# One-core decoder kernel: constants and weights kept across the phases, loaded a phase early, and a re-ordered expert phase

## The chip, the cores and the metric

The kernel runs on one core of a Trainium2 chip. The metric is the device time of one execution in microseconds; three runs of the kernel before gave 1529.31, 1551.59 and 1555.51 us (median 1551.59). All times inside an execution come from one profiled execution of 1545.51 us, whose span is 1543.7 us.

## The reference

Six layers follow one another on x of shape (16, 100, 256), each followed by a residual sum and a layer norm:

```python
x = _layernorm(x + _L0_attn_ref(x, ...))      # 16 heads, relative positions
x = _layernorm(x + _L0_xattn_ref(x, ctx, ...))  # 8 heads over 361 context rows of 192
x = _layernorm(x + _L0_ffn_ref(x, ...))       # low-rank 256 -> 64 -> 1024 -> 64 -> 256, gelu
x = _layernorm(x + _L1_attn_ref(x, ...))      # 16 heads, alibi bias
x = _layernorm(x + _L1_xattn_ref(x, ctx, mask, ...))
x = _layernorm(x + _L1_ffn_ref(x, ...))       # mixture of experts
# the last one:
logits = xt @ router_w.T + router_b           # xt: 1600 tokens, 8 experts
probs = softmax(logits); top 2 of 8, weights renormalised
out = sum over the two chosen experts of weight * (silu(xt @ w_up.T) @ w_down.T)
out = out + silu(xt @ shared_up.T) @ shared_down.T
```

## The kernel before, in words

There is one function for each layer, called a phase here: `relative_self`, `cross`, `lowrank_ffn`, `alibi_self`, `masked_cross`, `experts`. Each opens its own SBUF and PSUM buffers and semaphores, runs one block with an instruction list for each of the five engines, and ends with `clear`, which resets the semaphores behind a barrier of all engines. Only x stays in SBUF from one phase to the next. Inside a phase, tables by step (`STEPS1`, `beside1` and their like) put the projections of a later batch row beside the attention of the present one. SyncE (SP) issues the big transfers, the stacking of key and query pieces through DRAM above all, in an order written out by hand.

Because nothing else outlives a phase, every phase begins with loads: the 128x128 identity `ident` for PE transposes, `neghalf` for the power of the layer norm, and the packed weights of the phase. PE, DVE, ACT and POOL wait for them on `const_in` and `w_in`. The last phase has three more things to load: `consts5` (the router's weights and the routing's constants), `marks5`, and nine times two pieces of 512 KB of expert weights (`raw`, the up projection, in a ring of three buffers; `wd`, the down projection, all nine resident). Expert 0 is the shared one.

**The expert phase.** PE first transposes the 16 batch rows in 8 pairs (line 2399) and computes the router's logits (line 2418). DVE then chooses two experts for each token, counts, and makes for each of 32 blocks of 128 places a table of the tokens to fetch (`take`) and where to put the result (`put`): the generator `routing`, advanced a few steps at a time between other DVE work (`advance`). ACT takes the exponential of the logits (line 2568), PE counts earlier tokens (`count_earlier`, line 2478) and inverts the placement by matmul with one-hot matrices `at_lane` and `at_block` (`invert`, line 2485). `ITEMS` is the list of work: `FRONT` shared units (200 tokens each through the shared expert), then the 32 routed blocks, then the rest of the 8 shared units. For item i PE issues: turn(i+2) (transposes the tokens), up(i+1), down(i), turn_hidden(i+1). `invert` stands in iteration FRONT-2, ahead of the turn of the first routed block.

Each up weight is split in a high and a low half (`split`): ACT copies `raw` to `up_hi` (line 2537), POOL subtracts into `up_lo` (line 2585), 128x1024 each; a `raw` buffer is reloaded when its low half is made.

For the routed blocks POOL issues two indirect DMAs each: gather(j) fetches the 128 tokens of block j from `mid` in DRAM into `xg` (a ring of 4, line 2592), scatter(j) stores the result `y` (a ring of 3) to `m_rows` in DRAM (line 2597). POOL runs its list strictly in order: after 4 splits and gathers 0 to 2, for each j a split (while there are any), gather(j+3), scatter(j); scatter(j) waits for the copy of block j's result by DVE (`finish`, line 2778).

After the last scatter SP reads the rows back (line 2525), DVE adds the two weighted expert rows to x and takes the statistics (`combine`, lines 2783 to 2788, about 1.6 us for a batch row), POOL makes the inverse deviation, ACT normalises, SP stores. The first combines stand in the last three items, the others behind the loop.

## Time and profile before

| | us |
|---|---|
| runs | 1529.31, 1551.59, 1555.51 (median 1551.59) |
| the profiled execution | 1545.51 |
| its span | 1543.7 |
| phases, by the span | 0 to 247, 247 to 599, 599 to 692, 692 to 898, 898 to 1256, 1256 to 1543.7 |
| busy: PE, DVE, ACT, POOL | 1279.7, 805.9, 553.0, 536.2 |

The page names PE as busy for 83% of the span, but busy shares are means over six phases with different limits. What matters for an edit at a phase's start is which wait ends last there; what matters for the 32 routed blocks is the distance from one block to the next, and what PE waits for in between. Times in a timeline row are the start from the span's beginning and the duration, both in us.

### The profile page before, as it was taken

To read this page: it belongs to the slowest core of one execution; us is meant where nothing else is said; L and a number is where in the kernel's file an instruction comes from. 1 tells how busy PE (TensorE), PEld (TensorE's weight loads), DVE (VectorE), ACT (ScalarE), POOL (GpSimd) and SP (SyncE) were. 2 spreads that over 40 slices of the span, in tenths; PEclk is the share of its full clock that TensorE was granted. 3 is DMA by queue.
4 is the path that set the end of the run, shared out by engine and by line. 5 is a ranking of instruction groups with operands and counts; after the bars stand their busy time and mean duration, and the time that the engine had idled before them with its cause. 6 is when DMAs were issued, how large, how long until landed. Compare 5 with 4: busy or idle time off the path is not lost. (4 is left out here: it accounts for less than half of the span.)

```text
span 1543.7 us, 28500 instructions
## 1 busy us (share of the span) xinstructions
PE 1279.7 (83%) x11025; PEld 885.6 (57%) x11025; DVE 805.9 (52%) x1824; ACT 553.0 (36%) x1071; POOL 536.2 (35%) x702
## 2 busy tenths in 40 slices
PE   6999994797989896963899856999999958778893
PEld 4766762465656574532566633666666648566672
DVE  3576684565545463551455553656666626423336
ACT  3343431343324333531333323555555523222222
POOL 4343453342323222131555521333233211344435
PEclk8587565899879797766898977999999977889996
DMA  5422101553333421004332126534444231211114
GB/s 168 127 82 74 49 1 63 169 159 113 111 107 110 124 83 40 0 4 135 97 93 69 34 87 158 147 112 138 120 130 121 67 124 60 84 56 55 48 32 128
DMA packets 93462, 141.97 MB, mean 92 GB/s; under 512 B 11207, under 2 KB 73870, under 8 KB 92818
## 3 DMA queue, kind: packets, MB, share of 16 engines
q1 hardware_dynamic: 85474, 127.76, 28.5%
q0 software_dynamic: 3072, 7.48, 1.5%
q10 hardware_dynamic: 4784, 4.91, 1.1%
q8 instruction: 90, 1.47, 0.4%
q14 instruction: 42, 0.34, 0.1%
HBM read 100.83 MB, written 40.01 MB: 91 GB/s over the span
## 5 line engine op out<-in xcount | busy, mean ns | idle before, releaser
L2212 DVE TENSOR_REDUCE c_shift<-c_pa 100x1 f32<-100x361 f32 x256 | 133.6, 529 | 73.4 <-PE c_pa L1937 70.8
L2143 ACT ACTIVATE c_pT<-c_pb,c_colbias 128x400 f32<-128x400 f32 (+1 forms) x192 | 113.8, 593 | 93.6 <-PE c_pb L1949 93.2
L2164 POOL TENSOR_TENSOR c_dshift<-c_ident,c_shift 100x400 bf16<-100x400 f32 x64 | 54.5, 852 | 124.6 <-DVE c_shift L2212 124.6
L1009 DVE TENSOR_REDUCE c_shift<-c_pa 100x1 f32<-100x361 f32 x128 | 66.6, 526 | 55.3 <-PE c_pa L718 54.9
L1937 PE MATMUL c_pa<-c_kstack,c_qstack 97*100 97x361 bf16 x256 | 85.3, 339 | 11.8 <-DMA c_qstack<-c_qp 11.7
L387 POOL TENSOR_TENSOR s_dshift<-s_ident,s_shift 100x400 bf16<-100x400 f32 x64 | 55.1, 861 | 106.4 <-DVE s_shift L481 106.4
L936 ACT ACTIVATE c_pT<-c_pb 128x400 f32<-128x400 f32 (+1 forms) x96 | 48.3, 503 | 93.7 <-PE c_pb L731 93.4
L1659 POOL TENSOR_TENSOR s_dshift<-s_ident,s_shift 100x400 bf16<-100x400 f32 x64 | 54.5, 854 | 73.9 <-DVE s_shift L1715 73.4
L1963 PE MATMUL c_po<-c_pT,c_vx 128*32 128x100 f32 (+1 forms) x1536 | 72.3, 261 | 0.0
L1949 PEld LDWEIGHTS c_pb<-c_qstack,c_kstack 96*128 96x128 bf16 (+1 forms) x768 | 59.8, 109 | 17.4 <-issue 1.5
L1642 ACT ACTIVATE s_pT<-s_pb 100x400 f32<-100x400 f32 x64 | 32.2, 503 | 104.2 <-PE s_pb L1513 104.1
L1715 DVE TENSOR_REDUCE s_shift<-s_pa 100x4 f32<-100x400 f32 x64 | 36.7, 574 | 61.8 <-PE s_pa L1500 60.7
L370 ACT ACTIVATE s_pT<-s_s 100x400 f32<-100x400 f32 x64 | 34.3, 537 | 94.6 <-DVE s_s L487 85.2
L1946 PE MATMUL c_pb<-c_dshift,c_negones 100*128 100x400 bf16 (+1 forms) x192 | 67.6, 352 | 0.0
L1949 PE MATMUL c_pb<-c_qstack,c_kstack 96*128 96x100 bf16 (+1 forms) x768 | 66.9, 209 | 0.0
L2597 POOL DMA_INDIRECT m_rows<-m_y,m_put x32 | 32.5, 1015 | 95.0 <-DVE m_y L2778 92.2
L685 PE MATMUL c_pk<-c_cT,c_packed 96*128 96x361 f32 x128 | 56.1, 574 | 11.1 <-DVE c_cT L1065 8.7
L2541 ACT ACTIVATE m_xp_hi<-m_tp 128x256 fp32r<-128x256 f32 (+1 forms) x40 | 16.3, 407 | 131.6 <-PE m_tp L2410 99.4
L718 PE MATMUL c_pa<-c_kstack,c_qstack 96*100 96x361 bf16 x128 | 44.4, 349 | 20.9 <-issue 20.3
L2469 PE MATMUL m_dn<-m_wd,m_hT 128*128 x256 | 61.3, 382 | 0.0
L190 PE MATMUL s_pk<-s_qstack,s_wstack 99*100 99x64 bf16 x400 | 55.3, 305 | 5.0 <-DMA s_qstack<-s_qp 4.2
L2778 DVE COPY m_y<-m_dn 128x256 f32<-128x256 f32 x32 | 13.6, 424 | 85.7 <-PE m_dn L2469 85.7
(345 smaller groups left out, 3371.6 us busy)
## 6 DMA issues: line engine op xcount, KB each, us to landing
c_kstack<-c_kp SPq DMA_DIRECT2D x192, 181.0 KB, 3.3
c_kp<-c_kpieces SPq DMA_DIRECT2D x32, 543.0 KB, 4.3
s_qstack<-s_qp SPq DMA_DIRECT2D x48, 200.0 KB, 3.9
s_kstack<-s_kp SPq DMA_DIRECT2D x48, 200.0 KB, 3.8
c_qstack<-c_qp SPq DMA_DIRECT2D x48, 200.0 KB, 3.7
s_qp<-s_qpieces SPq DMA_DIRECT2D x8, 600.0 KB, 3.4
s_kp<-s_kpieces SPq DMA_DIRECT2D x8, 600.0 KB, 5.0
c_qp<-c_qpieces SPq DMA_DIRECT2D x8, 600.0 KB, 4.9
```

The lines of the kernel that those rows point to most:

```text
L190: last = mm(p[0:T, 64 * (i - i0):64 * (i - i0) + 64], wstack[:, REL0 - i:REL0 - i + T], queries_at(g, i), start=True, stop=True)
L387: nc.gpsimd.tensor_tensor(dshift[:, u % 4, :].rearrange("p (h t) -> p h t", h=4), i3, m, ALU.mult).then_inc(dshift_made, 1)
L685: last = mm(p[:, 0:S], w["wk1"][:, k, i * 128:(i + 1) * 128], cT[:, b % 2, k, :], start=(k == 0), stop=(k == 1))
L1009: v.tensor_reduce(shift[:, b % 2, h:h + 1], bank_of(("head", b, h))[0:T, 0:S], AX, ALU.max).then_inc(done["pa"], 1)
L1659: nc.gpsimd.tensor_tensor(dshift[:, d % 4, :].rearrange("p (h t) -> p h t", h=4), i3, m, ALU.mult).then_inc(dshift_made, 1)
L1937: mm(p[0:T, 0:S], qstack[0:97, b // G % 2, h, b % G * T:(b % G + 1) * T], kstack[0:97, b % 3, h, 0:S], start=True, stop=True).then_inc(sig ...
L1946: mm(p[0:J, 0:GT], negones[:, 0:J], dshift[:, d % 4, :], start=True, stop=True)
L1949: last = mm(p[0:J, u * T:(u + 1) * T], kstack[0:96, b % 3, h, j0:j0 + J], qstack[0:96, b // G % 2, h, b % G * T:(b % G + 1) * T], start=Fa ...
L1963: last = mm(p[32 * u:32 * u + 32, hg * T:(hg + 1) * T], vx[0:J, b % 2, j, 32 * h:32 * h + 32], pT[0:J, d % 3, j, u * T:(u + 1) * T], start ...
L2143: fn(pT[0:J, u % 3, j, :], bank_of(what)[0:J, 0:GT], ACT.Exp, bias=colbias[0:J, j, b:b + 1], scale=0.25).then_inc(done["pb"], 1)
L2212: v.tensor_reduce(shift[:, b % 2, h:h + 1], bank_of(("head", b, h))[0:T, 0:S], AX, ALU.max).then_inc(done["pa"], 1)
L2469: last = mm(p[:, 0:D], hT[:, i % 2, f * 128:(f + 1) * 128], wd[:, bass.ds(held[i], 1), f * D:(f + 1) * D].rearrange("p e d -> p (e d)"), s ...
```

## The change

A class `Kept` opens at the kernel's start the buffers that every phase uses: x, ident, neghalf, the constants of the last phase, three bias rows, and two weight buffers, `odd` and `even`. The phases read weights from them in turn, and each phase loads the next one's weights from the SP queue behind its own transfers. The down weights of all experts and the first two up weights are loaded during `masked_cross`, one 512 KB piece for each of eleven batch rows.

```diff
+class Kept:
+        self.x = sb("x", [T, B, D])
+        self.ident, self.neghalf = sb("ident", [128, 128]), sb("neghalf", [128, 4])
+        self.consts, self.marks = ...
+        self.b2, self.bv3, self.bo3 = ...
+        self.odd = sb("odd", [128, packed_size(PACKED1)])
+        self.even = sb("even", [128, packed_size(PACKED2)])
...
 # relative_self, SP, in the loop over g
+                    if g == 1:
+                        sync.dma_start(keep.odd[:], a["packed1"]).then_inc(later_in, 16)
+                        sync.dma_start(keep.consts[:], a["consts5"]).then_inc(later_in, 16)
+                        sync.dma_start(keep.marks[:], a["marks5"]).then_inc(later_in, 16)
+                    if g == 2:
+                        for row, name in ((keep.b2, "b2"), (keep.bv3, "bv3"), (keep.bo3, "bo3")):
+                            sync.dma_start(row[:], a[name].partition_broadcast(T)).then_inc(later_in, 16)
+                sync.wait_ge(later_in, 96)
...
 # cross: the three loads at the start go (masked_cross and the others likewise)
-                act.dma_start(packed[:], a["packed1"]).then_inc(w_in, 16)
-                act.dma_start(ident[:], a["ident"]).then_inc(const_in, 16)
-                act.dma_start(neghalf[:], a["neghalf"]).then_inc(const_in, 16)
-                act.wait_ge(w_in, 16)
+                    if b == G:
+                        sync.dma_start(keep.even[:], a["packed2"]).then_inc(later_in, 16)
...
 # lowrank_ffn
-                pe.wait_ge(const_in, 48)
                 turn(0)
-                pe.wait_ge(w_in, 16)
+                sync.dma_start(keep.odd[:, 0:packed_size(PACKED3)], a["packed3"]).then_inc(later_in, 16)
...
 # alibi_self
+                    if g == 1:
+                        sync.dma_start(keep.even[:, 0:packed_size(PACKED4)], a["packed4"]).then_inc(later_in, 16)
...
 # masked_cross, SP, at the end of the loop over b
+                    if 3 <= b < 3 + NE:
+                        sync.dma_start(wd[:, b - 3, :], a["experts"][b - 3][:, C * F:]).then_inc(down_in[b - 3], 16)
+                    if 12 <= b < 14:
+                        sync.dma_start(keep.odd[:, (b - 12) * C * F:(b - 11) * C * F], a["experts"][b - 12][:, 0:C * F]).then_inc(raw_in[b - 12], 16)
...
-FRONT = 5
+FRONT = 4
+RING = 8
+EARLY = 6
+COMBINE = {-3: range(0, 3), -2: range(3, 6), -1: range(6, 10)}
...
 # experts, PE
-                pe.wait_ge(ident_in, 16)
                 pair(("pair", 0), 0)
-                pe.wait_ge(const_in, 48)
...
 # experts, ACT
-                split(0)
+                for e in range(5):
+                    split(e)
                 high_x(0)
+                act.wait_ge(logit_made, 1)
+                fn(comb[:, 2]..., comb[:, 1]..., ACT.Exp).then_inc(exp_made, 1)
                 high_x(1)
                 hidden(0)
-                act.wait_ge(logit_made, 1)
-                fn(comb[:, 2]..., comb[:, 1]..., ACT.Exp).then_inc(exp_made, 1)
...
-                    if i < E:
-                        split(i + 1)
+                    for e in range(5 + 2 * i, min(7 + 2 * i, NE)):
+                        split(e)
...
 # experts, POOL
-                    if j >= 4:
-                        wait_full(pool, ("turn", FRONT + j - 4))
+                    if j >= RING:
+                        wait_full(pool, ("turn", FRONT + j - RING))
-                early = FRONT - 1
-                for e in range(early):
+                for e in range(NE):
                     split(e)
-                for j in range(3):
+                for j in range(EARLY):
                     gather(j)
                 for j in range(BLOCKS):
-                    if early + j < NE:
-                        split(early + j)
-                    if j + 3 < BLOCKS:
-                        gather(j + 3)
+                    if j + EARLY < BLOCKS:
+                        gather(j + EARLY)
                     scatter(j)
...
 # experts, DVE: 32 one-hot instructions become 4
-                    for m in range(2 * B):
-                        ins = v.tensor_scalar(at_lane[:, m, :], column, place[:, 2, m:m + 1], None, ALU.is_equal)
+                    for m in range(0, 2 * B, B // 2):
+                        ins = v.tensor_tensor(at_lane[:, m:m + B // 2, :], column.unsqueeze(1).broadcast_to([T, B // 2, 128]),
+                                              lane[:, m:m + B // 2].unsqueeze(2).broadcast_to([T, B // 2, 128]), ALU.is_equal)
...
-                    if i >= NITEMS - 3:
-                        for b in range(3 * (i - NITEMS + 3) - 1, 3 * (i - NITEMS + 3) + 2):
-                            if b >= 0:
-                                combine(b)
-                for b in range(8, B):
+                    for b in COMBINE.get(i - NITEMS, ()):
+                        combine(b)
+                for b in range(10, B):
                     combine(b)
```

The order of ACT's instructions at the start of the expert phase, before (`m_up_hi` is a split, `m_xp_hi` the copy of transposed tokens, `m_hT` the silu of a shared unit, `m_comb` the exponential):

```order
L2559 DMA m_ident<-in_ident 128x128
L2560 DMA m_consts<-in_consts 128x206
L2561 DMA m_marks<-in_marks 128x328
L2562 DMA m_neghalf<-in_neghalf 128x4
L2537 ACTIVATE m_up_hi<-m_raw 128x1024
L2541 ACTIVATE m_xp_hi<-m_tp 128x400 x2
L2548 ACT_TABLE_LOAD
L2548 ACTIVATE m_hT<-m_up 128x400 x2
L2568 ACT_TABLE_LOAD
L2568 ACTIVATE m_comb<-m_comb 100x128
L2541 ACTIVATE m_xp_hi<-m_tp 128x400
L2537 ACTIVATE m_up_hi<-m_raw 128x1024
```

The same place with the change:

```order
L2541 ACTIVATE m_up_hi<-keep_odd 128x1024 x2
L2541 ACTIVATE m_up_hi<-m_raw 128x1024 x3
L2545 ACTIVATE m_xp_hi<-m_tp 128x400
L2567 ACTIVATE m_comb<-m_comb 100x128
L2545 ACTIVATE m_xp_hi<-m_tp 128x400
L2552 ACT_TABLE_LOAD
L2552 ACTIVATE m_hT<-m_up 128x400 x2
L2545 ACTIVATE m_xp_hi<-m_tp 128x400
L2541 ACTIVATE m_up_hi<-m_raw 128x1024 x2
```

The exponential now stands ahead of the first silu, with no table load before it, the four loads are gone, and five splits stand ahead of everything.

POOL's order in the expert phase before, from its first instruction (`m_up_lo` is a split, `m_xg` a gather, `m_rows` a scatter):

```order
L2585 TENSOR_TENSOR m_up_lo<-m_raw,m_up_hi 128x1024 x4
L2592 DMA m_xg<-mid,m_take 128x256 x3
L2585 TENSOR_TENSOR m_up_lo<-m_raw,m_up_hi 128x1024
L2592 DMA m_xg<-mid,m_take 128x256
L2597 DMA m_rows<-m_y,m_put 3200x256
L2585 TENSOR_TENSOR m_up_lo<-m_raw,m_up_hi 128x1024
L2592 DMA m_xg<-mid,m_take 128x256
L2597 DMA m_rows<-m_y,m_put 3200x256
```

The same place with the change:

```order
L2586 TENSOR_TENSOR m_up_lo<-keep_odd,m_up_hi 128x1024 x2
L2586 TENSOR_TENSOR m_up_lo<-m_raw,m_up_hi 128x1024 x7
L2593 DMA m_xg<-mid,m_take 128x256 x7
L2598 DMA m_rows<-m_y,m_put 3200x256
L2593 DMA m_xg<-mid,m_take 128x256
L2598 DMA m_rows<-m_y,m_put 3200x256
```

All nine splits now stand ahead of the gathers, and seven gathers instead of four ahead of the first scatter.

## Rows read from the trace of the kernel before

**Rows 1.** Start of phases 2 to 5, timeline: start, duration, instruction, [idle before <-releaser].

```profile
254.34 0.88 DVE L1035 BATCH_NORM_STATS2 c_cbn<-c_cx 128x6 f32<-128x192 f32 x3 [6.34 <-DMA c_cx<-in_ctx]
...
599.99 0.36 SPq L1235 DMA_DIRECT2D f_ident<-in_ident  x1
...
606.38 1.60 PE L1176 MATMUL f_turn<-f_ident,x_all 100*128 100x100 f32 x8 [9.81 <-DMA f_b<-in_b]
...
693.02 3.51 POOL L1684 MEMSET s_v<- 100x4096 f32 x1 [1.19 <-POOLq L51]
...
699.36 1.59 PE L1473 MATMUL s_pk<-s_ident,x_all 100*128 100x100 f32 x8 [13.17 <-DMA s_neghalf<-in_neghalf]
...
902.02 10.72 DVE L2256 MEMSET c_qstack<- 1x12800 bf16 x1 [2.72 <-issue]
```

**Rows 2.** DMA issues: instruction, count, KB each, median us to landing.

```profile
m_wd<-in_experts SPq DMA_DIRECT2D x9, 512.0 KB, 5.0
```

**Rows 3.** Start of the expert phase, timeline.

```profile
1257.07 0.06 DVE L2800 MEMSET m_chosen<- 100x4 uint32 x1 [2.92 <-PEq L51]
...
1266.68 0.93 PE L2399 MATMUL m_tp<-m_ident,x_all 100*128 100x100 f32 x4 [3.88 <-DMA m_neghalf<-in_neghalf]
```

**Rows 4.** Routing beside the shared units in front, timeline.

```profile
1291.03 0.29 DVE L2642 TENSOR_REDUCE m_top<-m_comb 100x16 f32<-100x128 f32 x1 [6.69 <-ACT m_comb L2568]
...
1296.98 0.26 PE L2476 MATMUL m_ht<-m_chosen,m_marks 100*100 100x136 bf16 x1 [1.66 <-DVE m_chosen L2667]
...
1300.01 2.30 DVE L2692 TENSOR_TENSOR m_small<-m_small 100x8 f32<-100x8 f32 x1
...
1314.43 1.37 DVE L2719 TENSOR_SCALAR m_at_lane<-m_marks,m_place 100x128 bf16<-100x128 bf16 x8
...
1319.32 1.10 PE L2485 MATMUL m_ht<-m_at_block,m_at_lane 100*128 100x64 bf16 x32
...
1325.22 0.66 PE L2410 MATMUL m_tp<-m_ident,m_xg 128*128 128x128 f32 x2 [4.80 <-DMA m_xg<-mid,m_take]
```

**Rows 5.** DVE groups, window 1282 to 1320: busy us, mean ns, idle before.

```profile
L2719 DVE TENSOR_SCALAR m_at_lane<-m_marks,m_place 100x128 bf16<-100x128 bf16 x32 | 7.3, 302 | 0.0
...
L2716 DVE TENSOR_TENSOR m_at_block<-m_at_block,m_consts 100x1024 bf16<-100x1024 bf16 x1 | 1.2, 1226 | 0.0
...
L2688 DVE TENSOR_TENSOR m_wide<-m_consts,m_small 100x64 f32<-100x64 f32 x1 | 0.2, 216 | 0.0
```

**Rows 6.** PE's waits, window 1342 to 1496: us in total, times, longest.

```profile
PE m_tp L2410 <- DMA m_xg<-mid,m_take: 23.0, 19, 6.3
```

**Rows 7.** Routed blocks, timeline: hidden transposes of two blocks, first and second-last result copied.

```profile
1342.37 0.60 PE L2452 MATMUL m_ht<-m_ident,m_hid 128*128 128x128 f32 x4
...
1342.57 0.42 DVE L2778 COPY m_y<-m_dn 128x256 f32<-128x256 f32 x1 [2.29 <-PE m_dn L2469]
...
1346.17 0.60 PE L2452 MATMUL m_ht<-m_ident,m_hid 128*128 128x128 f32 x4
...
1495.73 0.42 DVE L2778 COPY m_y<-m_dn 128x256 f32<-128x256 f32 x1 [2.04 <-PE m_dn L2469]
```

**Rows 8.** Stretch 1375 to 1495: us, busy PE, PEld, DVE, ACT, POOL, PEclk, DMA, GB/s.

```profile
1375.00:1495.00 120.00, 104.16 (x502) 81.42 (x501) 38.55 (x75) 24.64 (x50) 47.90 (x49) 1.00 0.16 50
```

**Rows 9.** End of the expert phase, timeline: last finish of items 37 and 38, stores, last normalise.

```profile
1507.43 0.42 DVE L2774 TENSOR_TENSOR x_all<-m_dn,x_all 100x256 f32<-100x256 f32 x1 [1.30 <-PE m_dn L2463]
...
1513.55 0.42 DVE L2774 TENSOR_TENSOR x_all<-m_dn,x_all 100x256 f32<-100x256 f32 x1 [1.30 <-PE m_dn L2463]
...
1519.49 19.62 SPq L2528 DMA_DIRECT2D out<-x_all  x13
...
1538.20 0.60 ACT L2557 ACTIVATE x_all<-x_all,m_shifted,m_rstd 100x256 f32<-100x256 f32 x1 [0.70 <-POOL m_shifted L2623]
```

**Rows 10.** SP's waits over the span: us in total, times, longest (line 2039 is in masked_cross).

```profile
SPq L2039 <- POOL c_kpieces L2177: 98.7, 13, 10.5
```

**Rows 11.** PE's waits, window 920 to 1256 (in masked_cross): us in total, times, longest.

```profile
PE c_pa L1937 <- DMA c_qstack<-c_qp: 11.7, 1, 11.7
```

More of the change, by code:

```diff
@@ L589, in sem @@
             return sems[-1]
-        packed = sb("packed", [128, sum(size(shape) for _, _, shape in PACKED1)])
-        w, at = {}, 0
+        packed, w, at = keep.odd, {}, 0
         for name, parts, shape in PACKED1:
@@ L1118, with lowrank_ffn @@
 LAG2 = 3
-def lowrank_ffn(nc, a, x):
+def lowrank_ffn(nc, a, keep):
+    x, ident, neghalf, b2 = keep.x, keep.ident, keep.neghalf, keep.b2
     with ExitStack() as ctx:
@@ L1131, in sem @@
             return sems[-1]
-        packed = sb("packed", [128, sum(size(shape) for _, _, shape in PACKED2)])
-        w, at = {}, 0
+        packed, w, at = keep.even, {}, 0
         for name, parts, shape in PACKED2:
@@ L1397, in sem @@
             return sems[-1]
-        packed = sb("packed", [128, sum(size(shape) for _, _, shape in PACKED3)])
+        packed = keep.odd
         wqkv = packed[:, 0:C * 3 * D].rearrange("p (c n) -> p c n", c=C)
@@ L1827, in sem @@
             return sems[-1]
-        packed = sb("packed", [128, sum(size(shape) for _, _, shape in PACKED4)])
-        w, at = {}, 0
+        packed, w, at = keep.even, {}, 0
         for name, parts, shape in PACKED4:
@@ L2295, in expert_for, with experts @@
     return 0 if kind == "shared" else min(n, E - 1) + 1
-def experts(nc, a, x, mid, out):
+def experts(nc, a, keep, mid, out, wd, down_in, raw_in):
+    x, ident, neghalf, consts, marks = keep.x, keep.ident, keep.neghalf, keep.consts, keep.marks
     with ExitStack() as ctx:
@@ L2345, in experts @@
         done = {r: sem(f"{r}_done") for r in depth}
-        ident_in, const_in = sem("ident_in"), sem("const_in")
-        raw_in, down_in = [sem(f"raw_in{i}") for i in range(3)], [sem(f"down_in{i}") for i in range(NE)]
         half_hi, half_lo = sem("half_hi"), sem("half_lo")
@@ L2350, in experts @@
         logit_made, exp_made, chosen_made, places_made, words_made, tables_made = (sem(n) for n in ("logit_made", "exp_made", "chosen_made", "places_made", "words_made", "tables_made"))
-        taken, put_out = [sem(f"taken{i}") for i in range(4)], [sem(f"put_out{i}") for i in range(3)]
+        taken, put_out = [sem(f"taken{i}") for i in range(RING)], [sem(f"put_out{i}") for i in range(3)]
         rows_in = [sem(f"rows_in{i}") for i in range(NP)]
@@ L2369, in done_of, with slot_of @@
             return done[fills[key][0]]
+        def slot_of(e):
+            return e if e < 2 else 2 + (e - 2) % 3
         def width(i):
@@ L2708, in assign @@
                     yield
-                    then(v.tensor_copy(place[:, 1:3], place_i[:, 1:3]))
+                    v.tensor_copy(lane[:], place_i[:, 2])
+                    then(v.tensor_copy(place[:, 1], place_i[:, 1]))
                     yield
@@ L2924 @@
     mid = nc.dram_tensor("mid", (B, T, D), F32).ap()
-    with nc.sbuf_tensor("x_all", [T, B, D], F32) as x:
-        relative_self(nc, aps, x)
-        cross(nc, aps, x)
-        lowrank_ffn(nc, aps, x)
-        alibi_self(nc, aps, x)
-        masked_cross(nc, aps, x, mid)
-        experts(nc, aps, x, mid, out)
+    with ExitStack() as ctx:
+        keep = Kept(nc, ctx)
+        relative_self(nc, aps, keep)
+        cross(nc, aps, keep)
+        lowrank_ffn(nc, aps, keep)
+        alibi_self(nc, aps, keep)
+        wd = ctx.enter_context(nc.sbuf_tensor("wd", [128, NE, FC * D], F32))
+        down_in, raw_in = ([ctx.enter_context(nc.semaphore(f"{name}_in{i}")) for i in range(n)] for name, n in (("down", NE), ("raw", 5)))
+        masked_cross(nc, aps, keep, mid, wd, down_in, raw_in)
+        experts(nc, aps, keep, mid, out, wd, down_in, raw_in)
     r = run_bass_kernel_spmd(nc, [arrays], core_ids=[0])
```

118 lines of the change are left out of this document (47 added, 71 removed).

## The prediction

> **What bounds the kernel now.** I read the windows by phase first, then the timeline around each start of a phase, then the waits of PE in the expert phase, and last the order of the instructions on POOL and ACT there.
>
> At the start of a phase the reader is to see PE idle until a load has landed, though the other engines were free long before. lowrank_ffn's first instruction is issued at 599.99, PE's first matmul starts at 606.38; alibi_self begins at 693.02, PE at 699.36 [rows 1]. The expert phase begins at 1257.07 and its second pair of transposes, held by the last of four small loads, starts at 1266.68 [rows 3]. masked_cross differs: there DVE fills a row of 12800 elements on one partition for 10.72 us, from 902.02 to 912.74 [rows 1], and all that follows on DVE waits for that, whatever the loads do.
>
> In the routed blocks the reader is to see one wait come back: PE waits 19 times, 23.0 us, for a gather [rows 6]. The order on POOL explains it: gather(j+3) stands ahead of scatter(j), so gather(j+4) is issued only when block j's result has been copied and its scatter issued; the next turn PE can reach by then is that of block j+4 itself. From the first result to the thirty-first it takes 1495.73 - 1342.57 = 153.2 us for 30 blocks, 5.11 each, while two blocks without such a wait lie 1346.17 - 1342.37 = 3.80 apart [rows 7].
>
> **The starts of phases.** Each sum here is the wait of the first instruction, taken down to the start of the phase.
> cross: DVE idles 6.34 us for the context rows [rows 1], which stay a load at the start. They travel beside 1 MB of packed weights and the identity, which go. The nearest row for a landing is 5.0 us for 512 KB [rows 2], which would leave a gain of 1.3; the ends are 0 (the other loads never slowed them) and 6.34 (they land at once). The context rows are about half of 512 KB, so I stay near the row and take 2.0.
> lowrank_ffn: 606.38 - 600.05 = 6.3 us. Its weights are already there, and the chain behind PE's first transposes moves as a whole. alibi_self: 699.36 - 693.05 = 6.3 us; of its loads the bias table alone is left, which PE needs only after all projections of the first group.
> masked_cross: 0, because the fill hides the loads; were the fill gone, the loads would have been worth what they are elsewhere, about 6.
> Sum 14.6 us.
>
> **The loads that move** cost nothing in this sum. Four packed weights and the constants stand on SP behind the transfers of a step. Eleven pieces of 512 KB stand in masked_cross, one for each batch row; SP waits there for POOL 98.7 us in 13 waits, 7.6 each [rows 10], and a piece lands in 5.0 [rows 2]. PE waits once in that phase for a transfer, in its ramp, before any of the pieces [rows 11]. That cover gone, each would cost up to its 5.0.
>
> **The start of the expert phase.** The first pair can start at 1257.1 and takes 0.93, so the second starts at 1258.0 instead of 1266.68: 8.7 us [rows 3]. ACT's five splits and POOL's first ones lie beside the router, where ACT and POOL have nothing else to do; without that cover ACT would reach the first unit later.
>
> **Routing with four units in front.** The exponential no longer waits behind the first shared unit; DVE's idle time of 6.69 us for it goes [rows 4]. But the next step, PE's count of earlier tokens, stands behind down(0), and waited 1.66 for DVE [rows 4]. So it comes 8.7 + 1.66 earlier, at 1286.6, ends by 1287.6, and from there routing is DVE's. Before, DVE took from about 1298.0 (count done) to 1315.8 (one-hot matrix done), 17.8 us [rows 4]. Two things change in it. The one-hot matrix cost 7.3 us in 32 instructions; its 4 new ones have 1024 elements each, as L2716 at 1.23 [rows 5], so 4.9: 2.4 less. The ends are 7.3 (128 elements still cost what an instruction of 128 costs) and 2.5 (half of 4.9, were such an instruction twice as fast); I take 4.9, since L2716 has as many elements, of the same type, and a broadcast operand like them. Against it, two splits now follow each other on POOL just then. One op of DVE with 8 elements took 2.30 us beside a split, where its neighbour with 64 took 0.22 [rows 4, 5]: 2.1 us lost to one split. I take both at their full 2.4, so 4.8 in place of 2.1: 2.7 more. The Trainium skill ("SBUF — State Buffer", section "Who interferes with whom") has the rule for it: a VectorE instruction with two SBUF inputs contends with a GpSimd instruction that reads SBUF, and the loser blocks completely; by it the sum stays as it is if each split meets such an instruction, and is 2.4 or 4.8 better where a split meets only reductions or reads of PSUM.
> So the matrix is ready at 1287.6 + 17.8 - 2.4 + 2.7 = 1305.7. PE has by then run out of shared units and waits. From the inversion to the first routed turn it took 1325.22 - 1319.32 = 5.9 [rows 4]; two results of the last unit that DVE must finish first add about 1. First routed turn: 1312.5 instead of 1325.22, 12.7 earlier, the 8.7 included.
>
> **The routed blocks.** From the first turn to the first result the list is the same, 1342.57 - 1325.22 = 17.35. Then gathers run six blocks ahead, and the wait goes. What is late next is PE itself: 3.80 for a block [rows 7], at a granted clock of 1.00, the level of 2.4 GHz [rows 8]. POOL is busy 47.90 of 120 us [rows 8], DVE and ACT less, so none of them takes over. A few short pauses for reading the table of experts bring me to 3.85. 30 x (5.11 - 3.85) = 37.7 us. The splits that stood between gathers in the first blocks are out of the way too; that is in the 5.11.
>
> **The tail** gets longer: a fourth shared unit stands behind the routed blocks. From the thirty-first result to the last finish of the first unit there it is 1507.43 - 1495.73 = 11.7; the next unit follows 6.1 later (1513.55) [rows 9]. Then three combines of 1.6 (13 stores in 19.62 us [rows 9]), the next unit, three more, the last unit and ten combines: 11.7 + 6.1 + 4.8 + 1.3 + 4.8 + 0.9 + 16 = 45.6, and 7 to the end of the span (1543.7, against a last normalise at 1538.20 and a last combine some 1.4 ahead). 52.6 against 48.0 before: 4.6 lost.
>
> **Sum.** 14.6 + 12.7 + 37.7 - 4.6 = 60.4 us. From the span 1543.7 that gives 1483, from the execution's 1545.51 about 1485. The median shown is 6 above that execution, the lowest run 16 below. I write 1487.
>
> **Rivals.**
> 1. *The blocks stay slower than 3.8.* Pauses that the gather wait now covers (POOL's two issues and the copies that release them, the ring of three results) could hold a block at 4.5. Against it: the two neighbours at 3.80 ran through all of that. Price 30 x 0.65 = 20: 1507. Chance 0.13.
> 2. *Routing is not exposed as I count it*: the splits do not block DVE, or the first turn comes at 1307. 5 us more gain: 1482. Chance 0.12.
> 3. *The change does not do what it says at the starts*: PE needs time of its own to begin a phase, hidden today under the loads. Price up to 3 or 4 us at four starts, 14: 1501. For it, nothing in the trace: SP, POOL and DVE begin their phases without it [rows 1, 3]. Chance 0.07.
> 4. *Slower: the early loads hold up the stacking of keys.* Place: SP's queue in masked_cross and the phases before. Each of eleven pieces delays the pieces behind it by its 5.0, and PE waits for them, 55 us; four packed weights of twice the size add 10 each, 40. All of it is 95: 1487 + 95 = 1582. It decides once more than 60 of the 95 reach PE. Against it: SP's 7.6 us of waiting per row [rows 10] and PE's single wait [rows 11]. For it, the Trainium skill ("DMA: Bandwidth & Descriptors", section "Issuing engines are not separate DMA queues") says that all transfers run on the same 16 engines and interleave; the trace of before cannot show that the 16 have room at the moment the keys travel. Chance 0.03.
>
> **How the numbers follow.** The forecast has 0.65: 1487, its own range 1474 to 1500 (cross from 1.3 to 6, routing and tail 5 either way, runs that differ by 1%). With rivals 1 to 3 and two uneven runs the range is 1466 to 1512. Two per cent of the median, 31 us, is about what a measurement of this kernel can tell from no change: faster means under 1520.6. The forecast and rivals 1 to 3 are there, unless two of them fall together (1521) or the early loads cost some 35: 0.90 faster, 0.07 the same, 0.03 slower.
>
> **What would show it.** Right: PE's first matmul within 1 us of the first DMA in lowrank_ffn and alibi_self; masked_cross as long as before; next to no wait of PE for a gather, and results about 3.8 us apart; PE idle 10 us or more between the units in front and the first routed turn; four units behind the blocks and a tail of some 53 us after the thirty-first result. Wrong: transfers ahead of PE in the chain of masked_cross, a block's distance over 4.3, or a granted clock below 1.00 in the blocks.

## The result, and the profile after

The changed kernel takes 1479.19 us (median of four runs, 1471.09 to 1487.17); the kernel before, beside it, 1543.95. The ratio is 0.961, 95% interval 0.950 to 0.972. The profiled execution took 1475.82 us, its span is 1474.0, against 1545.51 and 1543.7 before: 69.7 us less, where the sum said 60.4. The medians differ by 64.8 us, and in a repeat (the last run below) by 59.5, so the two profiled executions flatter the change a little.

Where the 69.7 went, by stretches cut at the same instructions in both traces (us; the first turn is PE's transpose of the first gathered tokens, a result is DVE's copy into `m_y`). The phases before start at 247.66, 599.99, 693.02, 899.03 and 1257.07:

| stretch | before | after | gain | forecast |
|---|---|---|---|---|
| relative_self | 247.66 | 247.91 | -0.25 | 0 |
| cross | 352.33 | 343.38 | 8.95 | 2.0 |
| lowrank_ffn | 93.03 | 85.85 | 7.18 | 6.3 |
| alibi_self | 206.01 | 201.57 | 4.44 | 6.3 |
| masked_cross | 358.04 | 357.28 | 0.76 | 0 |
| experts, start to first turn | 68.15 | 53.41 | 14.74 | 12.7 |
| first turn to first result | 17.35 | 18.26 | -0.91 | 0 |
| 30 blocks | 153.16 | 113.43 | 39.73 | 37.7 |
| thirty-first result to the end of the span | 47.97 | 52.91 | -4.94 | -4.6 |

**Starts of phases.** The timeline of the kernel after, at the starts of cross, lowrank_ffn, alibi_self and masked_cross (start, duration, instruction, [idle before <-releaser]):

```profile
250.81 0.88 DVE L1059 BATCH_NORM_STATS2 c_cbn<-c_cx 128x6 f32<-128x192 f32 x3 [2.57 <-DMA c_cx<-in_ctx]
...
591.29 0.37 SPq L1255 DMA_DIRECT2D keep_odd<-in_packed  x1
...
591.34 1.56 PE L1198 MATMUL f_turn<-keep_ident,keep_x 100*128 100x100 f32 x8 [3.47 <-PEq L70]
...
677.14 3.51 POOL L1695 MEMSET s_v<- 100x4096 f32 x1 [1.17 <-POOLq L70]
...
677.18 1.57 PE L1489 MATMUL s_pk<-keep_ident,keep_x 100*128 100x100 f32 x8 [6.36 <-PEq L70]
...
677.29 3.43 DVE L1775 CAST s_identb<-keep_ident 100x100 bf16<-100x100 f32 x1
...
678.78 1.93 DVE L1752 COPY s_xT<-s_pk 128x400 f32<-128x400 f32 x1
...
881.70 10.72 DVE L2260 MEMSET c_qstack<- 1x12800 bf16 x1 [2.72 <-issue]
```

Against [rows 1], PE starts 0.05 us after the first instruction of lowrank_ffn and 0.04 after that of alibi_self, where it was 6.4 and 6.3. The idle time that its first matmul still shows is PE's sequencer coming through the end of the last phase (line 70 is in `clear`), not a load. In alibi_self a part is given back at once: DVE's cast now meets POOL's write of the same phase and takes 3.43 us, ending 0.07 us behind that write, and the copy behind the cast on DVE ends with it after 1.93, where the one in the last experiment below takes 0.57. The fill in masked_cross stands as it was.

**The expert phase.** The exponential, PE's count, POOL's last two splits, DVE beside them, the one-hot matrix, the inversion, the first gather, the first turn, then the first and the thirty-first result:

```profile
1253.20 0.30 ACT L2567 ACTIVATE m_comb<-m_comb 100x128 f32<-100x128 f32 x1
...
1265.06 0.22 PE L2483 MATMUL m_ht<-m_chosen,keep_marks 100*100 100x136 bf16 x1
...
1267.97 4.72 POOL L2586 TENSOR_TENSOR m_up_lo<-m_raw,m_up_hi 128x1024 fp32r<-128x1024 f32 x2 [2.60 <-ACT m_up_hi L2541]
...
1268.08 2.41 DVE L2697 TENSOR_TENSOR m_wide<-m_comb 100x128 f32<-100x128 f32 x1
...
1270.41 2.42 DVE L2698 TENSOR_TENSOR m_wide<-m_comb 100x128 f32<-100x128 f32 x1
...
1278.00 4.62 DVE L2718 TENSOR_TENSOR keep_even<-keep_marks,m_lane 100x1024 bf16<-100x1024 bf16 x4
...
1282.68 1.89 PE L2492 MATMUL m_ht<-m_at_block,keep_even 100*128 100x64 bf16 x32 [6.17 <-DVE keep_even L2718]
...
1286.19 1.23 POOL L2593 DMA_INDIRECT m_xg<-mid,m_take  x1 [13.51 <-DVE m_take L2747]
...
1289.40 0.66 PE L2417 MATMUL m_tp<-keep_ident,m_xg 128*128 128x128 f32 x2 [4.83 <-DMA m_xg<-mid,m_take]
...
1307.66 0.42 DVE L2778 COPY m_y<-m_dn 128x256 f32<-128x256 f32 x1 [2.29 <-PE m_dn L2476]
...
1421.09 0.42 DVE L2778 COPY m_y<-m_dn 128x256 f32<-128x256 f32 x1 [2.04 <-PE m_dn L2476]
```

Two instructions on DVE of 128 elements take 2.41 and 2.42 us inside the two splits. The blocks come every 3.78 us, and in them the view of PE's waits is empty. Ahead of them PE idles 6.17 and 4.83 us, 11.0 in all, around the inversion, where the prediction named 10 or more. The windows view of the 30 blocks (us, busy PE, PEld, DVE, ACT, POOL with counts, PEclk, DMA share, GB/s) has PE busy from end to end, where it was 104.16 of 120 [rows 8]:

```profile
1307.66:1421.09 113.43, 113.43 (x604) 97.93 (x603) 44.73 (x90) 29.57 (x60) 54.64 (x55) 1.00 0.19 59
```

The tail's first combine and last normalise, which answer to [rows 9]:

```profile
1439.62 0.48 DVE L2783 SCALAR_TENSOR_TENSOR keep_x<-wd,m_top,keep_x 100x256 f32<-100x256 f32 x1
...
1468.47 0.60 ACT L2561 ACTIVATE keep_x<-keep_x,m_shifted,m_rstd 100x256 f32<-100x256 f32 x1 [0.70 <-POOL m_shifted L2621]
```

### The profile page after: what moved, and what is told of

Same layout as the page of the kernel before. It is cut to its first block and busy times, and to the rows that moved or that the text cites. A ratio compares the mean times of both kernels' runs of the same rounds, so it can differ in the third digit from the quotient of the medians.

```text
span 1474.0 us, 28455 instructions
## 1 busy us (share of the span) xinstructions
PE 1254.3 (85%) x11025; PEld 875.7 (59%) x11025; DVE 802.4 (54%) x1797; ACT 550.3 (37%) x1069; POOL 536.3 (36%) x702
## 5 line engine op out<-in xcount | busy, mean ns | idle before, releaser
L2216 DVE TENSOR_REDUCE c_shift<-c_pa 100x1 f32<-100x361 f32 x256 | 133.6, 530 | 72.4 <-PE c_pa L1943 69.7
L2169 POOL TENSOR_TENSOR c_dshift<-keep_ident,c_shift 100x400 bf16<-100x400 f32 x64 | 54.5, 852 | 123.8 <-DVE c_shift L2216 123.8
L415 POOL TENSOR_TENSOR s_dshift<-keep_ident,s_shift 100x400 bf16<-100x400 f32 x64 | 55.1, 861 | 106.6 <-DVE s_shift L509 106.6
L1670 POOL TENSOR_TENSOR s_dshift<-keep_ident,s_shift 100x400 bf16<-100x400 f32 x64 | 54.5, 854 | 74.6 <-DVE s_shift L1724 74.1
L713 PE MATMUL c_pk<-c_cT,keep_odd 96*128 96x361 f32 x128 | 53.6, 553 | 11.6 <-DVE c_cT L1089 9.3
L2476 PE MATMUL m_dn<-wd,m_hT 128*128 x256 | 60.5, 379 | 0.0
L1969 PEld LDWEIGHTS c_po<-c_pT,c_vx 128*32 128x32 f32 (+1 forms) x1536 | 30.3, 108 | 48.6 <-issue 30.4
L210 PEld LDWEIGHTS s_pk<-s_qstack,s_wstack 99*100 99x100 bf16 x400 | 51.6, 180 | 10.0 <-issue 8.3
```

Of the source, the lines that this page charges most:

```text
L210: last = mm(p[0:T, 64 * (i - i0):64 * (i - i0) + 64], wstack[:, REL0 - i:REL0 - i + T], queries_at(g, i), start=True, stop=True)
L415: nc.gpsimd.tensor_tensor(dshift[:, u % 4, :].rearrange("p (h t) -> p h t", h=4), i3, m, ALU.mult).then_inc(dshift_made, 1)
L1670: nc.gpsimd.tensor_tensor(dshift[:, d % 4, :].rearrange("p (h t) -> p h t", h=4), i3, m, ALU.mult).then_inc(dshift_made, 1)
L1969: last = mm(p[32 * u:32 * u + 32, hg * T:(hg + 1) * T], vx[0:J, b % 2, j, 32 * h:32 * h + 32], pT[0:J, d % 3, j, u * T:(u + 1) * T], start ...
L2169: nc.gpsimd.tensor_tensor(dshift[:, d % 4, :].rearrange("p (h t) -> p h t", h=4), i3, m, ALU.mult).then_inc(dshift_made, 1)
L2216: v.tensor_reduce(shift[:, b % 2, h:h + 1], bank_of(("head", b, h))[0:T, 0:S], AX, ALU.max).then_inc(done["pa"], 1)
```

## The experiments

Each kernel has a profile, so the stretches can be set side by side. "Changed" is the kernel after; all edits start from it. The medians were taken on different chips, with the kernel before between 1535.28 and 1546.52 beside them.

| kernel | median us | cross | ffn | alibi | masked | to first turn | to first result | 30 blocks | rest |
|---|---|---|---|---|---|---|---|---|---|
| before | 1543.95 | 352.33 | 93.03 | 206.01 | 358.04 | 68.15 | 17.35 | 153.16 | 47.97 |
| changed | 1479.19 | 343.38 | 85.85 | 201.57 | 357.28 | 53.41 | 18.26 | 113.43 | 52.91 |
| changed, again | 1484.28 | 350.13 | 85.93 | 207.03 | 358.20 | 53.50 | 18.39 | 113.43 | 52.93 |
| ring of 4 | 1504.90 | 340.81 | 86.75 | 210.15 | 357.10 | 53.29 | 18.26 | 143.80 | 52.93 |
| ring of 5 | 1481.04 | 341.76 | 84.15 | 204.90 | 357.41 | 53.31 | 18.24 | 113.44 | 52.86 |
| two splits late | 1473.23 | 355.67 | 85.65 | 205.53 | 357.84 | 49.24 | 17.17 | 113.43 | 52.88 |
| ffn loads at start | 1484.72 | 334.18 | 93.01 | 203.27 | 357.23 | 53.22 | 18.27 | 113.43 | 52.88 |
| expert weights late | 1478.42 | 341.56 | 86.38 | 202.99 | 357.12 | 55.72 | 17.14 | 113.43 | 52.85 |
| five units in front | 1475.93 | 352.16 | 85.55 | 204.79 | 358.13 | 57.74 | 18.21 | 113.42 | 46.70 |
| exponential late | 1485.34 | 348.63 | 85.55 | 211.99 | 358.03 | 56.97 | 18.45 | 113.44 | 52.83 |
| fill late | 1474.37 | 345.29 | 85.66 | 208.79 | 351.61 | 53.32 | 18.30 | 113.42 | 52.91 |
| 1.3 MB beside cross | 1474.02 | 345.07 | 84.13 | 203.92 | 357.79 | 53.55 | 18.44 | 113.43 | 52.84 |
| four edits | 1459.17 | 346.77 | 87.27 | 200.16 | 352.96 | 49.33 | 17.15 | 113.43 | 48.32 |

The four columns on the right repeat to 0.4 us where nothing in them was edited, while cross lies anywhere from 341 to 356 with the same instructions, alibi_self from 202 to 212, and relative_self, which is not in the table, from 241.2 to 247.9. An effect of a few us is therefore read from its own stretch, not from the medians.

**A ring of 4, a ring of 5.**

```diff
-RING = 8
-EARLY = 6
+RING = 4        # second kernel: RING = 5, EARLY = 4
+EARLY = 3
```

> The changed kernel with a gather ring of 4 and three gathers issued ahead, as before; the nine splits stay in front of the gathers. Theory (the ring's lead is what the blocks gained): PE's wait for gathers comes back to 15 to 25 us in all, the 30 blocks from the first to the thirty-first result take 145 to 153 us instead of 113.4, and the time rises by 30 to 40 us, to about 1510 to 1520. Rival (the splits that stood between the gathers were the cause): the blocks stay at 3.8 us each, 1479.

> The changed kernel with a ring of 5 and four gathers ahead. Theory (a gather was issued one block too late; one more block of lead is 3.8 us, against 1.3 us lost per block): nearly all of the gain is there already, PE waits under 4 us for gathers, 30 blocks in 113 to 117 us, 1479 to 1483. Rival (gathers need several blocks to land, so each buffer more gives a part): 4.2 to 4.8 us a block, 1492 to 1510.

Ring of 4: 1504.9, 30 blocks in 143.80, the wait is back in the view of PE's waits (us in total, times, longest), as [rows 6] had it:

```profile
PE m_tp L2417 <- DMA m_xg<-mid,m_take: 17.1, 18, 1.5
```

Ring of 5: 113.44 and no such wait at all. So 30.4 of the 39.7 us are one block of lead, and the last three buffers of the eight give nothing. (The view counts only 17.1 of the 30.4 as idle. From result to result the second block takes 5.60 instead of 3.77, with 1.34 of idle time in it: a wait costs more than the idle time shown.)

The other 9.3 lie in the first four blocks, by the traces. The first four distances between results are 3.80, 11.96, 3.77 and 9.43 in the kernel before and 3.77, 5.60, 3.78 and 5.57 with the ring of 4, 10.2 us apart; the other 26 together are 0.9 shorter before. The second distance before:

```profile
1344.84 2.39 POOL L2585 TENSOR_TENSOR m_up_lo<-m_raw,m_up_hi 128x1024 fp32r<-128x1024 f32 x1
...
1347.26 0.33 SPq L2518 DMA_DIRECT2D m_raw<-in_experts  x1
...
1347.39 0.98 POOL L2592 DMA_INDIRECT m_xg<-mid,m_take  x1 [0.16 <-issue]
...
1353.07 0.66 PE L2410 MATMUL m_tp<-m_ident,m_xg 128*128 128x128 f32 x2 [6.30 <-DMA m_xg<-mid,m_take]
```

The gather stands behind a split, goes out 0.1 us after the reload of expert weights (512 KB, and 512 KB more behind them) and lands in 5.5 us; its counterpart in the ring of 4 has no split and no reload beside it and lands in 2.8. PE idles 6.30 instead of 1.34, and the mean granted clock of that distance is 0.71 instead of 1.00. What the split, the slower landing and the clock are worth each by itself is not shown: no run put the splits and reloads back beside a ring of 4. The expected 145 to 153 us and 1510 to 1520 for the ring of 4 were a little high.

**Two splits behind the first gathers.**

```diff
-                for e in range(NE):
+                for e in range(NE - 2):
                     split(e)
                 for j in range(EARLY):
                     gather(j)
+                for e in range(NE - 2, NE):
+                    split(e)
```

> The changed kernel with POOL's last two splits issued behind the first six gathers instead of in front of them. Theory (the two instructions of DVE that took 2.41 and 2.42 us where 0.3 is usual were held by those splits): both fall to 0.3, the first routed turn comes 4 to 5 us earlier after the phase's start (53.5 to about 49), the blocks keep 3.8 us, and the time falls by 4 to 5, to about 1474. Rival 1 (the two instructions are slow for another reason): they stay at 2.4, no change. Rival 2 (the hold only moves, to DVE's copies in the first blocks): first turn 4 to 5 earlier, but the thirty-first result no more than 2 earlier.

The first turn comes 4.2 us earlier, the first result 5.3 (the stretch between them, 17.17 instead of 18.26, is at a mean granted clock of 0.89 instead of 0.84), and the blocks keep 113.43. The timeline there, with the same two instructions of DVE (lines 2699 and 2700 in this kernel):

```profile
1284.67 0.29 DVE L2699 TENSOR_TENSOR m_wide<-m_comb 100x128 f32<-100x128 f32 x1
1284.88 0.28 DVE L2700 TENSOR_TENSOR m_wide<-m_comb 100x128 f32<-100x128 f32 x1
```

They take 0.29 and 0.28: the splits had held them. Splits that stand between gathers cost the blocks nothing here, where six gathers are out ahead of them.

**Loads of lowrank_ffn at its start.**

```diff
             def _(sync):
+                sync.dma_start(ident[:], a["ident"]).then_inc(const_in, 16)
+                sync.dma_start(packed[:], a["packed2"]).then_inc(w_in, 16)
...
+                act.dma_start(neghalf[:], a["neghalf"]).then_inc(const_in, 16)
+                act.dma_start(b2[:], a["b2"].partition_broadcast(T)).then_inc(const_in, 16)
...
+                pe.wait_ge(const_in, 48)
                 turn(0)
+                pe.wait_ge(w_in, 16)
                 lower(0)
```

> The changed kernel, but lowrank_ffn loads the identity, the two small constants and its packed weights at its own start again, and waits for them; nothing else changes. Theory (the start of a phase was a wait for loads): PE's first matmul 6 us after the first DMA of the phase instead of 0.05, the phase 92 to 93 us long instead of 85.9, the time 6 to 7.5 higher, about 1486. Rival (PE needs most of that time to begin a phase anyway): phase longer by 0 to 3 us.

The load of the same weights in the middle of cross goes with this edit. The phase takes 93.01 us, 7.2 more, as long as before (93.03). PE's first matmul waits for the last of the small loads again, 6.1 us behind the first DMA:

```profile
575.39 0.36 SPq L1254 DMA_DIRECT2D keep_ident<-in_ident  x1
...
581.48 1.59 PE L1195 MATMUL f_turn<-keep_ident,keep_x 100*128 100x100 f32 x8 [9.51 <-DMA keep_b<-in_b]
```

The median, 1484.72, moved by less than the runs scatter (1468.65 to 1485.06); the profiled execution had a short cross, 334.18, and some 4 us of that are the load that goes there (see the section on the prediction).

**Expert weights in the expert phase.** The eleven pieces go from masked_cross back to the loop over experts:

```diff
-                    if 3 <= b < 3 + NE:
-                        sync.dma_start(wd[:, b - 3, :], ...).then_inc(down_in[b - 3], 16)
...
-                for e in range(2, NE):
+                for e in range(NE):
...
+                    sync.dma_start(wd[:, e, :], a["experts"][e][:, C * F:]).then_inc(down_in[e], 16)
```

> The changed kernel with the eleven 512 KB pieces of the experts' weights loaded in the expert phase again (each up-projection followed by its down-projection), none of them in masked_cross. Theory (the early loads cost nothing, and the experts' phase gained little by them): masked_cross keeps its 357.2 us within 0.5; 512 KB pass in about 1.7 us there, so the fifth up-projection lands some 18 us into the phase, ACT takes the first unit 1 to 4 us later, and the first routed turn follows 1 to 4 us later (53.4 to 54 to 58); the time rises by about 1 to 4. Rival 1 (the early loads held up the stacking of keys): masked_cross 3 us or more shorter. Rival 2 (the weights are needed early): first turn 8 us or more later.

masked_cross 357.12, the first turn 2.3 us later, the first result 1.2 later: the theory. The eleven early loads hold up nothing in masked_cross, and are worth 1 to 2 us; there the fourth rival has nothing left. This run does not test the weights that are loaded in the other phases, and in cross they do hold up the keys (see the section on the prediction).

**Five units in front.** `FRONT = 5` instead of 4, nothing else.

> The changed kernel with five shared units in front of the routed blocks, as before, and three behind. Theory (PE idles some 14 us in front of the first routed turn, waiting for routing, so a fifth unit there is half hidden): first routed turn 0 to 4 us later than 53.4 after the phase's start, the blocks unchanged, the tail after the thirty-first result 5 to 6.5 us shorter than 48.3 (to the last instruction but the stores' landing), the time 2 to 6 us lower. Rival (the fifth unit's finishes stand in DVE's order ahead of routing and hold it by the unit's whole length): first turn 6 or more later, no gain.

The first turn is 4.3 us later, a little more than expected, the rest 6.2 shorter: 1.9 us less in all. "Four units in front" by itself lost that much.

**The exponential behind the first unit's steps.**

```diff
-                act.wait_ge(logit_made, 1)
-                fn(comb[:, 2]..., ACT.Exp).then_inc(exp_made, 1)
                 high_x(1)
                 hidden(0)
+                act.wait_ge(logit_made, 1)
+                fn(comb[:, 2]..., ACT.Exp).then_inc(exp_made, 1)
```

> The changed kernel with the exponential of the router behind ACT's second and third step of the first unit again. Theory (PE counts earlier tokens only behind the whole first down-projection, so the earlier exponential had nothing to give): the exponential starts 5 to 6.5 us later than 17.2 after the phase's start, PE's count moves by 0 to 1.5 us, the first routed turn by 0 to 1.5, the time by as much. Rival (routing is the path from the logits on): first turn 5 to 6 us later, 1485.

Neither: the first turn is 3.6 us later. The timeline of POOL, DVE and PE:

```profile
1270.76 0.31 ACT L2569 ACTIVATE m_comb<-m_comb 100x128 f32<-100x128 f32 x1
...
1272.48 4.76 POOL L2586 TENSOR_TENSOR m_up_lo<-m_raw,m_up_hi 128x1024 fp32r<-128x1024 f32 x2 [13.88 <-ACT m_up_hi L2541]
1272.72 2.33 DVE L2662 SCALAR_TENSOR_TENSOR m_comb<-m_comb 100x128 f32<-100x128 f32 x1
1275.40 1.99 DVE L2642 TENSOR_TENSOR m_comb<-m_comb,m_top 100x128 f32<-100x128 f32 x1
...
1278.75 0.35 PE L2483 MATMUL m_ht<-m_chosen,keep_marks 100*100 100x136 bf16 x1 [3.36 <-DVE m_chosen L2665]
```

The exponential comes 7.6 us later, and the choice behind it runs into the two splits that it had escaped: 2.33 and 1.99 us where 0.29 is usual. That makes PE wait 3.36 us before the count. With the splits in front, the early exponential is worth 3.6 us; the prediction had given it the 1.66 us of the count's wait, and what I expected of this run had seen only the down-projection ahead of the count.

**The fill of masked_cross behind the first steps.**

```diff
-                v.memset(qstack[96:97], 1.0).then_inc(consts_made, 1)
                 dve.wait_ge(mask_in, 48)
...
                 do([("key", 0, 0), ("key", 0, 1), ("turn", 0, 0), ("query", 0, 0), ...])
+                v.memset(qstack[96:97], 1.0).then_inc(consts_made, 1)
```

with PE's wait for it moved from `turn(0)` to the first head.

> The changed kernel with one edit in masked_cross: DVE's fill of one row (12800 elements, 10.72 us) stands behind its first key and query steps instead of in front of them, and PE waits for it only before the first head. Theory (the fill holds the phase's whole ramp): DVE's first key remainder comes 8 us earlier, the first head 7 to 10 us earlier than 38.9 after the phase's start, and masked_cross takes 347 to 351 us instead of 357.2; the time falls by 6 to 10. Rival (what the ramp gains is given back when batch row 1's keys wait behind the fill, or PE falls to its lower clock earlier): masked_cross 354 us or more.

masked_cross 351.61, 5.7 us less. DVE's first remainder starts 6.7 us after the phase's start instead of 14.5, the first head 33.2 instead of 38.9; it now waits for the stacked queries and the fill, which end within half a microsecond of each other:

```profile
908.20 10.72 DVE L2269 MEMSET c_qstack<- 1x12800 bf16 x1 [2.72 <-issue]
...
919.41 0.81 PE L1943 MATMUL c_pa<-c_kstack,c_qstack 97*100 97x361 bf16 x2 [11.74 <-DMA c_qstack<-c_qp]
```

**1.3 MB beside the context rows of cross.** ACT's queue loads lowrank_ffn's weights at the start of cross; the later load by SP goes:

```diff
-                    if b == G:
-                        sync.dma_start(keep.even[:], a["packed2"]).then_inc(later_in, 16)
...
+                act.dma_start(keep.even[:], a["packed2"]).then_inc(later_in, 16)
                 act.wait_ge(pads_made, 1)
```

> The changed kernel with the 1284 KB of lowrank_ffn's packed weights loaded by ACT's queue at the start of cross instead of by SP's behind its fourth batch row: nothing in cross waits for them. Theory (cross's context rows landed late in the kernel before because 1 MB of weights travelled beside them, not because anything waited for those): DVE's first statistics start 6 to 7 us after the phase's first DMA instead of 2.8 to 3.7. Rival (the wait for the weights and constants was what the ramp lost): they start 2.8 to 3.7 us after it, as in the changed kernel. The time of the whole, 1475 to 1490, tells nothing of it.

DVE's first statistics start 7.15 us after the first DMA (6.68 before, 2.83 to 3.69 in the eleven other profiles without such a load):

```profile
243.93 0.41 SPq L854 DMA_DIRECT2D c_cx<-in_ctx  x1
...
251.08 0.88 DVE L1058 BATCH_NORM_STATS2 c_cbn<-c_cx 128x6 f32<-128x192 f32 x3 [6.82 <-DMA c_cx<-in_ctx]
```

Nothing waits for the weights; the context alone is late. It is the traffic beside it.

**Four edits together, and the changed kernel again.** The late splits and the late fill from above, and:

```diff
-                nc.gpsimd.memset(v16[:], 1.0).then_inc(ones_made, 1)     # alibi_self, POOL
...
-                v.tensor_copy(identb[:], ident[0:T, 0:T]).then_inc(consts_made, 1)
                 do([("turn", 0, 0)])
+                v.memset(v16[:], 1.0).then_inc(ones_made, 1)
+                v.tensor_copy(identb[:], ident[0:T, 0:T]).then_inc(consts_made, 1)
...
-COMBINE = {-3: range(0, 3), -2: range(3, 6), -1: range(6, 10)}
+COMBINE = {-4: range(0, 3), -3: range(3, 6), -2: range(6, 9), -1: range(9, 10)}
```

> The changed kernel with four edits together: POOL's last two splits behind the first six gathers; the 10.72 us fill in masked_cross behind DVE's first key and query steps; in alibi_self the ones of the value buffer written by DVE behind its first copy, and the cast of the identity behind that, so that POOL's write and DVE's cast no longer meet; the combines of the first rows behind the first shared unit of the tail instead of the second. Theory: the stretches add up: 5 from the splits, 5.7 from the fill, 2 from the ramp of alibi_self (its projections begin about 1.6 instead of 3.7 us after the phase's start) and 4 to 5 from the tail (44 instead of 48.3), together 16 to 18 us, so about 1462 and 0.988 of the changed kernel. Rival (what the phases in the middle gain is lost again in PE's granted clock, which those phases already differ in from run to run): the expert phase alone gains 9 to 10, about 1470.

> The changed kernel once more, as it is, beside the improved one on the same chip. Theory (the expert phase repeats to within 0.5 us, while the first four phases differ by up to 20 us between executions at different granted clocks): from the expert phase's start to the first routed turn 53.2 to 53.5, the 30 blocks 113.4, the tail 48.3, masked_cross 357 to 358, but cross anywhere between 334 and 356 and alibi_self between 201 and 212; the median 1475 to 1485. Rival (cross was shortened by more than its context load): cross 340 to 345 again at any clock.

In the changed kernel the expert phase repeats within 0.3 us, and cross takes 350.13 us this time: the theory.

1459.17 us (1452.19 to 1467.12 in six runs) beside 1484.28 for the changed kernel on the same chip (1476.55 to 1487.81): 0.983, and the runs do not overlap. Against before it is 0.947, interval 0.943 to 0.952. The expected stretches came: first turn 4.2 earlier, first result 5.4, rest 4.6 shorter, masked_cross 5.2. In alibi_self the copy and the cast are short again and the first projection starts 2.3 us after the phase's start instead of 3.7:

```profile
677.49 0.57 DVE L1751 COPY s_xT<-s_pk 128x400 f32<-128x400 f32 x1 [1.41 <-PE s_pk L1489]
678.17 2.34 PE L1498 MATMUL s_pk<-s_xT,keep_odd 128*128 128x400 f32 x3 [0.71 <-DVE s_xT L1751]
...
682.26 0.15 DVE L1776 CAST s_identb<-keep_ident 100x100 bf16<-100x100 f32 x1
```

These add to some 17 us; the rest of the 25 between the medians lies in phases that the edits leave alone, where executions differ anyway.

## Why the prediction was right, and where it was not

For most of the time it was right for the reasons given: the loads at the starts of lowrank_ffn and alibi_self, the fill, the lead of the gathers, the longer tail. In cross it was not, and that the profiled pair shows 8.95 us there is luck.

*cross, 2.0 forecast, 8.95 in the two traces.* At the start the mechanism was right and the term too small: the first statistics come 3.0 to 3.85 us earlier, in the middle of the range 0 to 6.34; I had stayed too near the row of a 512 KB transfer [rows 2]. The step that failed is that the loads that move "cost nothing in this sum". In the middle of cross SP issues lowrank_ffn's weights, 1284 KB, and 2 us behind them a store of key pieces, 543 KB. That store lands in 8.3 us, where it takes 4.1 in the kernel before. Only then does SP read the key pieces back, and the query pieces behind those, and PE's first head of the next group of batch rows follows 5.2 to 5.4 us after the first of the query pieces. After, then before:

```profile
342.49 0.39 SPq L905 DMA_DIRECT2D keep_even<-in_packed  x1
...
344.44 0.37 SPq L862 DMA_DIRECT2D c_kp<-c_kpieces  x1
...
352.83 3.76 SPq L868 DMA_DIRECT2D c_kstack<-c_kp  x6
...
356.63 1.87 SPq L882 DMA_DIRECT2D c_qstack<-c_qp  x3
...
361.86 0.51 PE L746 MATMUL c_pa<-c_kstack,c_qstack 96*100 96x361 bf16 x1 [10.73 <-issue]
```

```profile
345.77 0.37 SPq L836 DMA_DIRECT2D c_kp<-c_kpieces  x1
...
349.91 4.04 SPq L842 DMA_DIRECT2D c_kstack<-c_kp  x6
...
353.99 1.88 SPq L856 DMA_DIRECT2D c_qstack<-c_qp  x3
...
359.37 0.51 PE L718 MATMUL c_pa<-c_kstack,c_qstack 96*100 96x361 bf16 x1 [6.91 <-issue]
```

PE's wait there is 9.69 to 11.54 us in the ten profiles with that load and 6.25 to 6.91 in the three without it (before, the ffn's loads at its start, 1.3 MB beside cross). So about 4 us are lost in the middle, as much as the start gives: the fourth rival's mechanism, at one place. (The key stores of relative_self and alibi_self land within 1 us of what they take before.) The two leave nothing of the 2.0, and the 8.95 cannot be put down to the change. The windows view of the whole phase, for the kernel before, the changed one, the one with two splits late and the one with a ring of 4, the last three with the same instructions in cross:

```profile
247.66:599.99 352.33, 293.76 (x3168) 201.35 (x3168) 185.21 (x495) 121.47 (x256) 104.81 (x165) 0.87 0.39 114
```

```profile
247.91:591.29 343.38, 284.97 (x3168) 196.28 (x3168) 184.81 (x495) 121.28 (x256) 104.55 (x165) 0.89 0.40 117
```

```profile
247.69:603.36 355.67, 294.90 (x3168) 202.38 (x3168) 185.24 (x495) 121.71 (x256) 104.69 (x165) 0.86 0.39 113
```

```profile
243.51:584.32 340.81, 283.03 (x3168) 195.22 (x3168) 184.61 (x495) 121.55 (x256) 104.57 (x165) 0.91 0.41 118
```

The same 3168 matmuls take PE from 283.0 to 294.9 us, in step with the mean granted clock (0.91 to 0.86, a mean of stretches at 2.4 and at 1.2 GHz); DVE, ACT and POOL are busy equally long. At the same clock as before, 0.87, the kernel with five units in front has 352.16 us here, against 352.33. The changed kernel itself took 343.38 in one profile and 350.13 in the other. A phase whose PE pauses again and again gets a different share of its time at the lower level in each execution. What decides it is open. One profile of before and one of after could not have told a term of 2 from one of 9 here.

*lowrank_ffn, 6.3, got 7.18*, and undoing it gave back 7.2, while cross got back its 4: loaded early at this place, the weights gain some 3 us by these two figures, and not 7. *alibi_self, 6.3, got 4.44*, inside what the phase differs by between executions; its ramp tells more: the first projection came 8.80 us after the start and comes 3.70 now, 5.1 less. Here failed that a phase's ramp "moves as a whole", written of lowrank_ffn and taken over for this phase: the wait for the loads had kept POOL's 3.51 us write and DVE's cast apart, 0.21 became 3.43. The Trainium skill ("SBUF — State Buffer", section "Who interferes with whom") says that a VectorE copy or cast in a two-port mode and a GpSimd instruction lock each other out for a whole instruction; the trace agrees for the cast, 3.43 us beside a write of 3.51, and the edit that takes them apart brings it to 0.15. In which mode the cast ran no run shows.

*masked_cross, 0, got 0.76*, between 357.1 and 358.2 wherever the fill stands in front. I wrote that without the fill the loads would have been worth about 6. With the loads gone, moving the fill behind the first steps gave 5.7; that the loads would have held the ramp as long in its place is not shown, since no run has the late fill with the loads at the start.

*Start to first turn, 12.7, got 14.74.* Both splits met an instruction as I had counted, 2.41 and 2.42, and the one-hot matrix took 4.62 for 4.9. The count came at 1265.06, 29.1 us after the phase's start instead of 39.9: 10.8 earlier against 10.4 forecast. Of the 2.0 us that the sum lacked, 0.4 lie ahead of the count and 1.6 behind it, in three parts of about half a microsecond. The sum counted the splits as 4.8 in place of 2.1, whole durations against a loss; beyond the 0.29 that each instruction takes alone the two lost 4.2, so 2.1 more and not 2.7. The one-hot matrix had taken 7.5 from its first to its last instruction. And DVE took the count up 1.05 us after it began, where that had been 1.59. The early exponential gave more than the 1.66 of the count's wait: 3.6 us, because it lets the choice slip past the first splits.

*Blocks, 37.7, got 39.73:* 3.78 us each, PE without a pause; the pauses that I had allowed for did not come. *First turn to first result, 0, got -0.9:* the mean granted clock there is 0.84, 0.88 before. *Tail, -4.6, got -4.94.*

In the rivals, 60 of the fourth one's 95 us would have brought the kernel back to 1547, as long as before; slower by two per cent takes all 95.

## What to carry to other kernels

Ask of a prefetch ring how many steps of lead it gives at the moment of issue, and compare one step with the time lost per step: here one more buffer did all that four did. A load at a phase's start costs its whole landing time only where nothing else holds the ramp; when it goes, look at once for the two instructions that it had kept apart and for the fill that becomes the next wait. Where the load goes instead, look at the transfer issued right behind it: if a chain hangs on that one, the chain pays. Before explaining a few microseconds in a long stretch, look at how much that stretch differs between two executions of the same code.

## What the runs showed of the hardware

The granted clock of a phase that pauses often differs between executions of the same program: the same cross at 0.86 to 0.91, 355.67 to 340.81 us. The routed blocks, in which PE never pauses, repeat to 0.02 us: 113.42 to 113.44 in eleven profiles. A transfer that nobody waits for, 1284 KB on another queue, puts off the start of the work on 271 KB of context by some 4 us (7.15 us after the first DMA, against 2.83 to 3.69). The same 1284 KB on the same queue bring the landing of a 543 KB store issued 2 us behind them from 3.9 to 4.1 us to 7.6 to 9.2. A gather of 128 rows beside 1 MB of expert weights lands in 5.5 us, and in 2.8 without them. DVE's fill of 12800 elements on one partition takes 10.72 us in every profile.
